# Twenty calls of idle TensorE products left out of a graph attention kernel

## What was changed

The definitions of `fill_start` and `fill_end` and their twenty calls are removed. All other calls stay in their order. The five products that `keep_busy(5)` runs at the very start stay too.

```diff
-            def fill_start(n):
-                pe.wait_ge(ones_set, 1)
-                keep_busy(2)
-
-            def fill_end(n):
-                pe.wait_ge(wh_set, count(5, PAIRS - 1, 5))
-                for _ in range(2):
-                    pe.matmul(wh_ps[:, 0, 0:N], ones[:, :], ones[:, :], start=True, stop=True)
             def opening():
                 spread_a_out()
-                fill_start(0)
                 project(0, 0, 0)
...
                 transpose_h(1)
-                fill_start(1)
                 spread_f2(0, 1)
-                fill_start(2)
-                fill_start(3)
                 project(1, 0, 0)
...
                 project(1, 1, 0)
-                fill_start(4)
-                fill_start(5)
-                fill_start(6)
                 project(1, 1, 1)
                 transpose_prob(0, 0)
...
                 project(3, 1, 1)
-                fill_start(7)
                 attend2(0)
...
                 spread_g(PAIRS - 2)
-                fill_end(0)
                 attend(PAIRS - 1, 1)
...
                 spread_g(PAIRS - 1)
-                fill_end(1)
-                fill_end(2)
                 feed_forward2(PAIRS - 2)
                 transpose_prob2(PAIRS - 1)
                 attend2(PAIRS - 1)
-                fill_end(3)
-                fill_end(4)
-                fill_end(5)
-                fill_end(6)
-                fill_end(7)
                 transpose_o(PAIRS - 1)
-                fill_end(8)
                 feed_forward1(PAIRS - 1)
-                fill_end(9)
-                fill_end(10)
                 feed_forward2(PAIRS - 1)
-                fill_end(11)
```

## The computation

```python
def gat_heads(x, adj, W, a):
    Wh = einsum('bnf,hfo->bhno', x, W)
    e = (Wh @ a[:, :O])[..., :, None] + (Wh @ a[:, O:])[..., None, :]
    e = where(adj > 0, leaky(e, 0.01), -1e9)
    return einsum('bhnm,bhmo->bhno', softmax(e), Wh)

h = relu(layernorm(x))                       # x: 64 x 128 x 256
h = elu(gat_heads(h, adj, W_heads, a_heads)) # 4 heads of 256, joined to 1024
o = elu(gat_heads(h, adj, W_out, a_out))     # 1 head of 256
y = relu(o @ w1 + b1) @ w2 + b2 + o
out = x + layernorm(y) * gamma + beta
```

## Where the time went without the edit

| what | before |
|---|---|
| time, median of 3 runs | 737.5 us (737.5 to 737.52) |
| the profiled execution: time, span | 738.19 us, 736.3 us |
| TensorE matmuls busy | 722.6 us (98%) |
| weight loads busy | 708.3 us (96%) |
| ScalarE, VectorE, GpSimd busy | 581.6, 565.8, 225.3 us |
| TensorE in the chain that ended last | 97% of the span |
| mean granted TensorE clock | 0.998 |

### Profiler output for the unedited kernel

How to read it: one execution, slowest core, us unless ns; L and a number is a source line. 1 busy time by engine, 2 the same in 40 slices (tenths; PEclk the granted TensorE clock), 3 DMA queues, 4 the chain that set the end, 5 groups by cost and what they waited for, 6 DMA issues and landing times.

```text
span 736.3 us, 16940 instructions
## 1 busy us (share of the span) xinstructions
PE 722.6 (98%) x5604; PEld 708.3 (96%) x5604; DVE 565.8 (77%) x1797; ACT 581.6 (79%) x1671; POOL 225.3 (31%) x274
## 2 busy tenths in 40 slices
PE   9999999999999999999999999999999999999984
PEld 5999999999999999999999999999999999999974
DVE  6786788777788777787877778877778787677775
ACT  3788778887887888888888888788888888889751
POOL 4322332233322133332123332213333212322323
PEclk9999999999999999999999999999999999999999
DMA  7100111101111101111110111110111110100011
GB/s 225 30 16 2 44 59 32 34 24 43 45 44 44 31 16 44 44 45 44 40 31 20 44 45 44 45 31 15 45 44 45 44 40 31 34 2 16 29 44 43
DMA packets 29722, 29.34 MB, mean 40 GB/s; under 512 B 1986, under 2 KB 29634, under 8 KB 29635
## 3 DMA queue, kind: packets, MB, share of 16 engines
q1 hardware_dynamic: 29088, 27.73, 12.5%
q10 hardware_dynamic: 548, 0.53, 0.2%
HBM read 19.87 MB, written 8.39 MB: 38 GB/s over the span
## 4 chain that ended last, share of the span: by engine, by line
PE 97%; DVE 1%; issue 1%; ACT 1%; POOL 0%; POOLq 0%; DVEq 0%; ACTq 0%
PE at_ps L444 16%; PE wh_ps L367 8%; PE wh_ps L368 8%; PE wh_ps L372 8%; PE mix_ps L367 8%; PE mix_ps L368 8%; PE mix_ps L372 8%; PE ffn_ps L367 4%; PE ffn_ps L368 4%; PE ffn_ps L372 4%; PE ffn_ps L478 4%; PE sc_ps L415 4%; PE sc_ps L433 4%; PE wh_ps L382 2%; PE ffn_ps L487 2%; PE ffn_ps L525 1%
## 5 line engine op out<-in xcount | busy, mean ns | idle before, releaser
L1669 POOL TENSOR_TENSOR prob<-prob,pinv 128x512 f32<-128x512 f32 x64 | 70.7, 1104 | 247.9 <-DVE pinv L1182 247.9
L367 PE MATMUL mix_ps<-wo_hi,hc_hi 128*128 128x258 f32 x512 | 131.4, 294 | 0.6 <-ACT probT L846 0.6
L367 PE MATMUL wh_ps<-wh_hi,hT_hi 128*128 128x344 f32 x384 | 130.9, 343 | 0.0
L368 PE MATMUL mix_ps<-wo_lo,hc_hi 128*128 128x258 f32 x512 | 125.3, 282 | 0.0
L444 PE MATMUL at_ps<-probT,wh 128*128 128x128 f32 x1024 | 124.8, 275 | 0.0
L368 PE MATMUL wh_ps<-wh_lo,hT_hi 128*128 128x344 f32 x384 | 122.9, 322 | 0.0
L444 PEld LDWEIGHTS at_ps<-probT,wh 128*128 128x128 f32 x1024 | 119.6, 192 | 0.0
L816 ACT ACTIVATE prob<-score,nshift 128x128 f32<-128x128 f32 x256 | 99.7, 396 | 0.5 <-DVE nshift L1178 0.5
L367 PEld LDWEIGHTS mix_ps<-wo_hi,hc_hi 128*128 128x128 f32 x512 | 96.9, 189 | 1.5 <-issue 0.8
L368 PEld LDWEIGHTS mix_ps<-wo_lo,hc_hi 128*128 128x128 f32 x512 | 96.9, 189 | 0.8
L372 PE MATMUL wh_ps<-wh_hi,hT_lo 128*128 128x344 f32 x384 | 92.4, 321 | 0.0
(11 more groups left out here) (102 smaller groups left out, 1712.6 us busy)
## 6 DMA issues: line engine op xcount, KB each, us to landing
x_sb<-in_x SPq DMA_DIRECT2D x32, 256.0 KB, 2.8
xr<-in_x SPq DMA_DIRECT2D x32, 256.0 KB, 2.9
out<-out_sb SPq DMA_DIRECT2D x32, 256.0 KB, 2.2
wo_raw<-in_L_gnn_W_out SPq DMA_DIRECT2D x1, 1024.0 KB, 8.1
wh_raw<-in_L_gnn_W_heads SPq DMA_DIRECT2D x2, 256.0 KB, 4.7
wh_raw<-in_L_gnn_W_heads ACTq DMA_DIRECT2D x2, 256.0 KB, 5.3
w_raw<-in_L_gnn_w SPq DMA_DIRECT2D x2, 256.0 KB, 7.7
b_b<-in_L_gnn_b SPq DMA_DIRECT2D x1, 128.0 KB, 6.7
```

What stands on the lines that cost most here:

```text
L367: pe.matmul(dst, w_hi[c], m_hi[c], start=(c == 0), stop=False)
L368: pe.matmul(dst, w_hi[c], m_lo[c], start=False, stop=False)
L1669: pool.tensor_tensor(prob[:, b, :, :], prob[:, b, :, :], pinv[:, b, :].rearrange("p (h m) -> p h m", m=1).to_broadcast([P, H, N]), ALU.mul ...
```

## A guess before measuring

TensorE was taken to bound the kernel to about 703 us, then one pair's chain, with TensorE waiting for ScalarE and VectorE. 737.5 - 1.3 (opening) + 2.3 (closing) = 738.5 us, range 735.9 to 740.6 us.

## Timing with the edit

The edit hardly moved the run time (+0.26%).

| what | before | after |
|---|---|---|
| time, median of 14 runs each | 737.5 us (737.31 to 738.51) | 739.08 us (738.52 to 741.1) |
| the profiled execution: time, span | 738.19 us, 736.3 us | 740.69 us, 738.7 us |
| mean granted TensorE clock | 0.998 | 0.986 |

The ratio of after to before is 1.0026, with a 95% interval of 1.0017 to 1.0035: slower by 1.3 to 2.6 us. Runs of the changed kernel fall in two groups, seven at 738.5 to 738.8 us and six at 740.6 to 741.1 us, with one at 739.34 us and the median between them; the profiled execution is one of the second, so its trace shows a loss of 2.4 us where the median shows 1.6 us.

The account below looks back on a forecast made before the run.

Parts of the forecast that it names:

- 1.3 (opening): Opening calls: TensorE time saved there is kept, 1.3 us together.
- slower by over 0.2%: Whole kernel: the time rises by more than 0.2%; chance 0.40.
- The closing calls cost nothing directly: Closing: the calls lie in waits for other engines' results, so leaving them out gives no direct gain.
- TensorE would idle for over 2 us three times: Closing: without the calls, TensorE has three waits of over 2 us each.
- The clock falls at about 722 us: Closing: TensorE's clock falls at about 722 us, from a fall 2.3 us after its last work before the change.
- the last pair's two feed-forward products lose 2.3 us in all: Closing: 24 matmuls of 0.12 us lose about 0.1 us each, 2.3 us; with attention and transposes 3.7 us.
- the first call: Opening, before pair 0's projections: about half of its 1.15 us comes back, 0.6 us, if the clock's rise stays put.
- the group of three: Opening, calls at 28.99 us (1.34 us): most covers a wait for GpSimd's product, so 0.3 us comes back.
- the last call: Opening, eighth call: its successor is ready, so 0.4 us comes back.
- Three opening calls: Opening, the three calls after the first: they end as the following operands become ready and give nothing.
- TensorE's lead in the opening is kept through the middle: Opening to about 703 us, where TensorE bounds the kernel: time it saves in the opening is kept.
- The other side: Clock holds through the closing, opening rise comes earlier: 735.7 to 736.2 us; faster by over 0.2% had chance 0.18.

## Afterwards

### Why the prediction was right

The prediction was 738.5 us, as 737.5 - 1.3 (opening) + 2.3 (closing); 739.08 us was measured, 0.26% more than before: the case slower by over 0.2%, which had a chance of 0.40, against 0.42 for a change within 0.2%. The main cause of the slowdown is TensorE's clock in the closing: without the idle products there it falls from its high to its low level in the waits of the last two pairs. With the closing calls alone left out the kernel took 740.9 us against 737.91 us, a ratio of 1.0031 (1.002 to 1.0042); with the opening calls alone left out it took 736.55 us. With seven of the twelve closing calls put back into the changed kernel, in its waits of 2.19 and 2.30 us, it took 736.58 us, and the granted clock stayed at 1.00 until the last product.

- *The closing calls cost nothing directly, since TensorE waits there anyway.* Right. Where the clock stays high with and without them, the starts say so: from the last pair's transposes to its first feed-forward product 2.15 us with the call between and 2.15 us without, and from that product to the second 4.07 and 4.05 us (the kernel without the opening calls, and the changed kernel with seven closing calls put back). In the trace of before, the calls ahead of those transposes end at 721.98 us, just ahead of the VectorE result that is needed, at 722.01 us; ahead of the next to last pair's second feed-forward product TensorE still waits 1.29 us behind the calls. The one call that lies before the waits, at 698.45 us, gives back nothing either: the lead of the changed kernel's trace is 1.76 us before its place and 1.75 us after it, where the changed kernel waits 0.40 us.
- *TensorE would idle for over 2 us three times.* Right: 2.19, 2.30 and 2.40 us in the trace after the change.
- *The clock falls at about 722 us, and the last pair's two feed-forward products lose 2.3 us in all.* The mechanism was right; the place was not. It was taken from one fall, some 2.3 us after TensorE's last work in the trace of before. In the profiled execution the clock fell at about 714.4 us, rose at 717.9 us and fell again at 721.3 us. So the second feed-forward product of the next to last pair lost time too (1.15 us on the way to the last attention), and the last pair's transposes (0.47 us), beside the two products forecast (1.23 and 1.29 us to the end): 4.1 us in this execution.

  Over all runs the closing cost 1.5 to 3.1 us, by the interval of the kernel without its closing calls. That the forecast 2.3 us lies in the middle of it is in part luck: single executions of that kernel lost about 1.1 us or about 3.1 us, and the two products of the forecast are only 2.5 of the 4.1 us of the trace. Which products ran at the low level in the quicker executions is not known, as none of them has a trace.

  The size of the loss of one product was right: 12 records of 256 columns took about 1.2 us more at 0.21 us a record than at 0.12 us, against 1.15 us forecast from the ratio of the projection's records.
- *The opening gives 1.3 us back: 0.6 by the first call, 0.3 by the group of three in front of the first softmax transposes, 0.4 by the last.* Right in sum: 1.25 us (0.6 to 1.9) with only the opening calls out. With the first call alone left out the kernel gained 0.74 us (0.1 to 1.3); that only half of the call's 1.15 us comes back is not settled by this interval, but the traces of all six kernels, compared at the same place of the clock's rise, give an estimate of 0.5 us. In the trace after the change the group of three brings 0.3 us (the lead grows from 1.06 to 1.35 us by the first softmax transposes) and the last call 0.44 us (from 1.30 to 1.74 us).
- *Three opening calls end as their successor's operands become ready, and give nothing.* Right: without them TensorE waits 1.0 us for those operands, and its lead grows by less than 0.1 us there (0.99 to 1.06 us).
- *TensorE's lead in the opening is kept through the middle.* Right: 1.74 us at 59 us and 1.74 us at 710 us.
- *The other side: the clock holds through the closing and the kernel takes 735.7 to 736.2 us.* That did not happen without the calls, but it is close to what the kernel does when only the opening calls are left out (736.55 us).

The Trainium skill, in "TensorE: Matmul & The Clock Gate", section "HAM oscillation", describes groups of products between waits of which each starts at the low level again. The traces here agree in part: after the change the products behind the waits of 2.19, 2.30 and 2.40 us ran at the low level, with a rise between the two falls, but with only the closing calls left out the product behind the wait of 2.19 us began at the high level and ran 1.3 us before the clock fell.

### What to carry to other kernels

A product whose result nobody reads can be worth its place where TensorE waits on another engine and work on the path follows: look for its worth in the clock after the wait, not in its own time. Judge such calls one place at a time: here those in the closing cost nothing and saved 1.5 to 3.1 us, while those in the opening, where TensorE was the bottleneck, cost 1.25 us (0.6 to 1.9). In a trace, compare the time per record of the same product early and late, since a busy share does not show the level of the clock: over the span TensorE was 98% busy before the change and 97% after it.

### What the runs showed of the hardware

Behind the same waits the clock fell at different places (read from stretches of 0.5 us). After the change it fell at 714.4 us, 0.1 us after the end of a wait of 2.19 us, and at 721.3 us, within a wait of 2.30 us. With only the closing calls left out it fell at 716.4 us, 1.3 us into the product behind the wait of 2.19 us (work from 715.13 us); it stayed high through the wait of 2.30 us and the transposes behind it, and fell at 723.2 us, in the next wait, of 1.49 us. With seven closing calls put back it fell 1.2 us into the product behind the wait of 2.40 us. So the length of a wait alone did not say which product pays. This may be why the times of the two kernels without closing calls fall in two groups; no run shows it.

Between its two falls the clock rose once in each of two traces: at 717.9 us after the change, following 3.1 us of products at the low level, within the wait of 0.46 us behind them, and at 719.8 us with only the closing calls left out, while the attention ran.

The rise in the opening came between 16.8 and 19.4 us in six traces with the same work up to 13.59 us. The Trainium skill, in "TensorE: Matmul & The Clock Gate", section "Part 1: The HAM clock gate", says that the number of slow products at the start differs from run to run of the same kernel, and these traces agree. With the same calls in the opening, a rise at 16.8 us in place of 19.4 us brought the first products behind pair 0's projections 1.16 us forward (21.24 against 22.40 us). So one pair of traces can mislead: of the lead of 1.74 us in the first pair, about 0.5 us (an estimate, by the ratio of 1.16 us to that shift of 2.6 us) came with the rise at 18.3 in place of 19.4 us. The rest, about 1.2 us, is near the 1.25 us of the runs.

The granted clock of the profile reads 1.00 from the start, also where the records are at the low level up to the rise (0.29 us a record against 0.16 us): at the beginning only the time per record shows it.
